# Graph attention on 128 graphs: a new order for the start, the last steps turned by TensorE, outputs six slots behind

**Profile.** One profiled execution on the slowest core, in us unless ns is written; L12 is line 12 of the kernel. 1 busy time (PEld: TensorE's weight loads), 2 busy tenths in 40 slices (PEclk: granted clock), 3 DMA queues, 4 the chain that ended last, 5 costly groups with the idle time before them and its releaser, 6 DMA issues.

```text
span 938.0 us, 27969 instructions
## 1 busy us (share of the span) xinstructions
PE 914.5 (97%) x10436; PEld 701.4 (75%) x10436; DVE 845.5 (90%) x1824; ACT 630.2 (67%) x1546; POOL 640.5 (68%) x1031
## 2 busy tenths in 40 slices
PE   7789999999999999999999999999999999999997
PEld 6567777777777777777777777777777777777764
DVE  6899999999999999999999999999999999999885
ACT  4677676676676676676676676676676676676661
POOL 3587777777777777777677677677677677677641
DMA  5489998899899789889889999889888999898868
GB/s 180 72 145 172 165 160 191 157 176 184 167 165 183 159 176 182 170 164 180 174 148 197 171 164 176 180 154 187 168 169 178 177 150 189 158 181 176 157 102 194
DMA packets 458824, 157.11 MB, mean 167 GB/s; under 512 B 424337, under 2 KB 458641, under 8 KB 458689
## 3 DMA queue, kind: packets, MB, share of 16 engines
q1 hardware_dynamic: 457792, 155.12, 86.1%
q0 software_dynamic: 96, 0.20, 0.1%
q10 hardware_dynamic: 800, 0.00, 0.0%
HBM read 29.82 MB, written 25.17 MB: 59 GB/s over the span
## 4 chain that ended last, share of the span: by engine, by line
PE 91%; DVE 4%; DMA 1%; ACT 1%; issue 1%; SPq 1%; POOL 0%; DVEq 0%; POOLq 0%; ACTq 0%
PE ps_proj L238 76%; PE ps_scores L861 7%; PE ps_ctx L889 2%; PE ps_ctx L891 2%; PE ps_ctx L893 2%; DMA p_turned<-p_half 1%; PE ps_ctx L817 1%; ACT ps_scores L492 1%; DVE w_lo L571 1%; DVE qk_lo L619 1%; DVE p_half L645 0%; DMA c_turned<-h_half 0%; DVE masked L633 0%; DVE neg_max L639 0%; SPq L274 0%
## 5 line engine op out<-in xcount | busy, mean ns | idle before, releaser
L238 PE MATMUL ps_proj<-h_turned,w_hi 128*128 128x256 f16 x2298 | 383.4, 273 | 7.0 <-DVE qk_lo L619 4.1
L238 PE MATMUL ps_proj<-h_turned,w_lo 128*128 128x256 f16 x1149 | 313.2, 273 | 0.0
L477 ACT ACTIVATE qk_hi<-ps_proj,b_up 128x256 f16<-128x256 f32 x383 | 180.8, 474 | 112.5 <-PE ps_proj L238 112.5
L238 PEld LDWEIGHTS ps_proj<-h_turned,w_hi 128*128 128x128 f16 x2298 | 215.8, 98 | 32.5 <-issue 5.8
L492 ACT ACTIVATE ps_scores<-masked,neg_max 128x128 f32<-128x128 f32 x762 | 230.6, 359 | 1.1 <-DVE neg_max L639 0.9
L379 POOL CAST c_half<-context 128x384 f16<-128x384 f32 x124 | 63.6, 513 | 204.5 <-DVE context L663 204.5
L619 DVE SCALAR_TENSOR_TENSOR qk_lo<-ps_proj,b_up,qk_hi 128x256 f16<-128x256 f32 x383 | 182.4, 477 | 18.7 <-ACT qk_hi L477 17.2
L238 PE MATMUL ps_proj<-w_hi,c_turned 128*128 128x384 f16 x768 | 187.3, 326 | 1.3 <-DMA c_turned<-h_half 1.3
L238 PE MATMUL ps_proj<-w_hi,h_turned 128*128 128x384 f16 x756 | 185.0, 327 | 0.8 <-DVE qk_lo L619 0.8
L484 ACT ACTIVATE v_hi<-ps_proj 128x384 f16<-128x384 f32 x126 | 62.2, 494 | 158.3 <-PE ps_proj L238 158.3
L419 POOL TENSOR_TENSOR resid<-x_in,out_bias 128x384 f32<-128x384 f32 x128 | 127.9, 999 | 10.3
(11 more groups left out here) (93 smaller groups left out, 1605.1 us busy)
## 6 DMA issues: line engine op xcount, KB each, us to landing
x_in<-in_x_dram SPq DMA_DIRECT2D x63, 384.0 KB, 3.9
out_dram<-y_out SPq DMA_DIRECT2D x63, 384.0 KB, 3.3
p_turned<-p_half SPq DMA_TRANSPOSE x129, 4.6
adj_in<-in_adj_dram SPq DMA_DIRECT2D x64, 32.0 KB, 3.2
h_turned<-h_half SPq DMA_TRANSPOSE x126, 3.6
c_turned<-c_half SPq DMA_TRANSPOSE x124, 2.9
w_raw<-in_L_gnn_Wq_dram SPq DMA_DIRECT2D x1, 576.0 KB, 5.4
w_raw<-in_L_gnn_Wv_dram SPq DMA_DIRECT2D x1, 576.0 KB, 8.1
```

Source lines behind the costliest of these rows:

```text
L238: last = nc.tensor.matmul(o, w, m, start=start and i == 0, stop=stop and i == len(pairs) - 1)
L477: nc.scalar.activation(qk_hi[:, (k // 2) % 2, a, c, :], chunk_bank(k, c)[:, 0:PAIR], ACT.Identity, bias=b_up[:, a, c:c + 1]).then_inc(s_ch ...
```

**Starting point.**

| what | value |
|---|---|
| time, median of 3 (lowest, highest) | 941.54 us (940.28, 941.75) |
| time of the profiled execution | 939.82 us |
| its span | 938.0 us |
| granted TensorE clock | 1.00 |
| PE busy | 914.5 us (97%) |
| DVE busy | 845.5 us (90%) |
| POOL busy | 640.5 us (68%) |
| ACT busy | 630.2 us (67%) |
| chain that ended last, PE's share | 91% |

**Computes.**

```python
# x (128, 128, 384) float32, adj (128, 128, 128) bool; 6 heads of 64
def reference(x, adj, Wq, bq, Wk, bk, Wv, bv, Wf, bf):
    h = jnp.maximum(_layernorm(x, axis=-1), 0.0)
    q = _heads(h @ Wq + bq)
    k = _heads(h @ Wk + bk)
    v = _heads(h @ Wv + bv)
    scores = jnp.einsum('bhqd,bhkd->bhqk', q, k) / np.sqrt(HEAD_SIZE)
    probs = jax.nn.softmax(scores + jnp.where(adj, 0.0, NEG)[:, None], axis=-1)
    ctx = jnp.einsum('bhqk,bhkd->bhqd', probs, v)
    return x + ctx @ Wf + bf
```

**Change tried.** The output projection of a graph comes 6 slots after its softmax slot, not 8, and its store 8 slots, not 10. In the start the calls on ACT, DVE and PE are in another order, the warm-up is split up, and the last two chunks of graph pair 0's K use each other's PSUM bank. In the end the last probabilities, and the contexts of the last two graphs, are turned by TensorE into PSUM and copied or split from there by ACT and DVE, not turned by DMA; `turn_p(B - 3)` is issued before `turn_c(B - 5)`. The variance step and the sign of the mean are computed on GpSimd. The diff without declarations:

```diff
 TURN_BEHIND = 3
-OUT_BEHIND = 8
-STORE_BEHIND = 10
+OUT_BEHIND = 6
+STORE_BEHIND = 8
 C_RING = 6
...
         first_turned = [ps_scores[1][:, 1, 0:C * S], ps_proj[1][:, 0:C * S]]
+        last_turned = ps_scores[0][:, :, :].bitcast(F16)
+        late_turned = [ps_scores[1][:, j, 0:C * S] for j in range(2)]
         peak_sum = [ps_scores[0][:, 0, 0:1], ps_scores[0][:, 1, 0:1], ps_scores[1][:, 0, 0:1], ps_ctx[:, 0:1]]
...
                 return ps_scores[1][:, 1, :]
+            if k == 1 and c > 0:
+                return proj_bank(k - PROJ_AHEAD, C - c)
             return proj_bank(k - PROJ_AHEAD, c)
...
             def turn_c(t):
-                if t == B - 1:
-                    sp.wait_ge(s_last_c_lo, 1)
-                else:
-                    done(sp, s_c_lo, t)
+                done(sp, s_c_lo, t)
                 done(sp, s_y, t - C_RING)
...
                                            s_p_turned[p % 2], 16)
-
-            def turn_last_p(l):
-                if l == 0:
-                    sp.wait_ge(s_last_p_hi, 2)
-                    done(sp, s_pv, B - 3)
-                else:
-                    sp.wait_ge(s_last_p_lo, 2)
-                sp.dma_start_transpose(p_turned[:, (B - 1) % 2, l, :, :], p_half[:, (B - 1) % 2, l, :]).then_inc(
-                    s_last_p_turned[l], 16)
...
+            turn_p(B - 3)
             turn_c(B - 5)
-            turn_p(B - 3)
             store((LATE - 1) // 2)
...
             turn_c(B - 4)
-            turn_last_p(0)
-            turn_last_p(1)
             store((LATE + 1) // 2)
...
             store((LATE + 3) // 2)
-            turn_c(B - 2)
-            turn_c(B - 1)
             store((LATE + 5) // 2)
-            store((LATE + 7) // 2)
             store_one(B - 2)
...
                                     pattern=[[-1, P]], channel_multiplier=1).then_inc(s_ident, 1)
+            pool.wait_ge(s_ident, 2)
+            nc.gpsimd.tensor_copy(ident_half[:, :], ident[:, :]).then_inc(s_ident, 1)
             nc.gpsimd.memset(sixteenths[:, :], 1.0 / 16).then_inc(s_ones_w, 1)
...
                 done(pool, s_context, t)
-                if t >= B - 4:
+                if t >= LATE_SPLIT:
                     h_turn_landed(pool, t)
...
             def norm_factors(m):
-                col = slice(m % 4, m % 4 + 1)
-                done(pool, s_stats, m)
+                i = m % 4
+                col = slice(i, i + 1)
+                done(pool, s_mean_var, m)
                 done(pool, s_h, m - 4)
+                nc.gpsimd.tensor_scalar(var_eps[:, col], mean_var[:, i, 1:2], H_UP ** -2, EPS * H_UP ** -2, ALU.mult,
+                                        ALU.add).then_inc(s_var_eps, 1)
+                done(pool, s_var_eps, m)
                 if m == 0:
...
                 done(pool, s_rstd, m)
-                nc.gpsimd.tensor_tensor(shift[:, col], neg_mean[:, col], rstd[:, col], ALU.mult).then_inc(s_shift, 1)
+                nc.gpsimd.tensor_scalar(shift[:, col], mean_var[:, i, 0:1], rstd[:, col], -1.0, ALU.mult,
+                                        ALU.mult).then_inc(s_shift, 1)
...
                 i = j % 4
+                done(act, s_rstd, j)
                 done(act, s_shift, j)
...
             matrix_hi(2)
-            chunk(0, 0)
-            chunk(0, 1)
-            chunk(0, 2)
+            for c in range(C):
+                chunk(0, c)
+            matrix_hi(1)
             normalise_x(2)
             normalise_x(3)
-            matrix_hi(1)
             v_high(0)
             v_high(1)
-            chunk(1, 0)
+            for c in range(C):
+                chunk(1, c)
             normalise_x(4)
-            chunk(1, 1)
-            chunk(1, 2)
             for g in range(2):
...
                                      ACT.Copy).then_inc(s_last_p_hi, 1)
-            done(act, s_context, B - 1)
-            h_turn_landed(act, B - 1)
-            nc.scalar.activation(context_half(B - 1)[:, 0, :], context[:, (B - 1) % 2, :],
-                                 ACT.Copy).then_inc(s_last_c_hi, 1)
+            act.wait_ge(s_last_p_turn[0], 1)
+            done(act, s_pv, B - 3)
+            nc.scalar.activation(p_turned[:, last, 0, :, :].rearrange("p h k -> p (h k)"), last_turned[:, 0, 0:HEADS * S],
+                                 ACT.Copy).then_inc(s_last_p_turned[0], 1)
+            for j in range(2):
+                done(act, s_late_turn, j)
+                nc.scalar.activation(c_turned[:, (LATE_TURN + j) % C_RING, 0, :, :],
+                                     late_turned[j].rearrange("p (c t) -> p c t", c=C), ACT.Copy).then_inc(s_late_hi, 1)
...
                 i = m % 4
+                done(dve, s_shift, m - 4)
                 if m == 0:
...
                 nc.vector.bn_aggr(mean_var[:, i, :], stats[:, i, :]).then_inc(s_mean_var, 1)
-
-            def moments_out(m):
-                i = m % 4
-                done(dve, s_shift, m - 4)
-                done(dve, s_mean_var, m)
-                nc.vector.tensor_scalar(var_eps[:, i:i + 1], mean_var[:, i, 1:2], H_UP ** -2, EPS * H_UP ** -2,
-                                        ALU.mult, ALU.add)
-                nc.vector.tensor_scalar(neg_mean[:, i:i + 1], mean_var[:, i, 0:1], -1.0, None,
-                                        ALU.mult).then_inc(s_stats, 1)
...
                                         ALU.mult).then_inc(s_context, 1)
+
+            def late_low(j):
+                done(dve, s_late_hi, j)
+                ring = (LATE_TURN + j) % C_RING
+                nc.vector.tensor_tensor(c_turned[:, ring, 1, :, :], late_turned[j].rearrange("p (c t) -> p c t", c=C),
+                                        c_turned[:, ring, 0, :, :], ALU.subtract).then_inc(s_late_lo, 1)
...
                     chunk(k, 0)
-                    if has(m):
-                        moments_out(m)
                     chunk(k, 1)
...
                     chunk(k, 0)
-                    if has(m):
-                        moments_out(m)
                     if has(g):
...
             moments(0)
-            moments_out(0)
             moments(1)
-            moments_out(1)
             matrix_peak(0)
...
                                     apply_absolute_value=True).then_inc(s_b_peak, 1)
+            first_low(0)
             scales(0, 0)
+            first_low(1)
             matrix_peak(2)
-            first_low(0)
-            first_low(1)
             up_bias(0)
...
             matrix_peak(1)
+            matrix_lo(2)
+            scales(1, 2)
+            moments(2)
+            moments(3)
+            up_bias(1)
             chunk(0, 0)
-            matrix_lo(2)
-            for m in range(2, 4):
-                moments(m)
-                moments_out(m)
-            scales(1, 2)
+            matrix_lo(1)
             chunk(0, 1)
             chunk(0, 2)
-            up_bias(1)
-            matrix_lo(1)
             v_low(0)
+            moments(4)
             v_low(1)
+            chunk(1, 0)
+            chunk(1, 1)
             nc.vector.scalar_tensor_tensor(score_scale, pow2[:, 0:1], 1.0 / (H_UP * H_UP * D ** 0.5), pow2[:, 1:2],
...
             nc.vector.tensor_tensor(out_bias[:, :], ps_ctx[:, 0:H], bf_rows[:, :], ALU.add).then_inc(s_out_bias, 1)
-            moments(4)
-            moments_out(4)
-            for c in range(C):
-                chunk(1, c)
+            chunk(1, 2)
             moments(5)
-            moments_out(5)
             matrix_peak(3)
...
             normalise(B - 3)
-            for y in range(LATE + 2, LATE + 4):
-                add_residual(y)
+            dve.wait_ge(s_last_p_turn[1], 1)
+            nc.vector.tensor_copy(p_turned[:, last, 1, :, :].rearrange("p h k -> p (h k)"),
+                                  last_turned[:, 1, 0:HEADS * S]).then_inc(s_last_p_turned[1], 1)
+            add_residual(LATE + 2)
             normalise(B - 2)
+            add_residual(LATE + 3)
+            late_low(0)
+            normalise(B - 1)
             add_residual(LATE + 4)
-            normalise(B - 1)
-            dve.wait_ge(s_last_c_hi, 1)
-            half = context_half(B - 1)
-            nc.vector.tensor_tensor(half[:, 1, :], context[:, (B - 1) % 2, :], half[:, 0, :],
-                                    ALU.subtract).then_inc(s_last_c_lo, 1)
-            add_residual(LATE + 5)
-            for y in range(LATE + 6, B):
+            late_low(1)
+            for y in range(LATE + 5, B):
                 add_residual(y)
...
                 last.then_inc(s_first_turn, 1)
+
+            def turn_last_p(l):
+                if l == 0:
+                    pe.wait_ge(s_last_p_hi, 2)
+                    done(pe, s_p_lo, B - 2)
+                else:
+                    pe.wait_ge(s_last_p_lo, 2)
+                for b in range(HEADS):
+                    last = nc.tensor.transpose(last_turned[:, l, b * S:(b + 1) * S],
+                                               p_half[:, (B - 1) % 2, l, b * S:(b + 1) * S], ident_half[:, :])
```

(72 more changed lines are left out.)

**Outcome.** The kernel now needs 0.51% less time.

The changed kernel took 936.26 us, the median of 5 runs (935.40 to 938.95); the kernel before, timed beside it, took 941.54 us (940.28 to 942.12, 5 runs). The ratio is 0.9949, with a 95% interval of 0.9932 to 0.9966: 5.3 us less, inside the stated range, and three fifths of what was forecast (8.8 us). The profiled executions differ by less: spans of 934.3 and 938.0 us, so 3.7 us.

The account below looks back on a forecast made before the run. TensorE was taken to bound the kernel in the long middle (busy 833.25 of 835 us). Start -4.5, end about -4 and statistics steps -0.3 us summed to about -9 us: 932.7 us, range 929.0 to 937.0.

Parts of the forecast that it names:

- -4.5 us for the start: Start: K's first chunk and slot 0 come earlier, part lost again while VectorE catches up; net -4.5 us.
- about -4 us for the end: End: turns by TensorE save 3.3 and 3.5 us, two more output projections in full slots cost 2.9; net about -4 us.
- The middle doesn't change: Middle, 60 to 895 us: TensorE bounds the kernel, busy 833.25 of 835 us, while VectorE has 66 us to spare.
- slot 0 5 us earlier: Start: the bank rotation no longer makes slot 0 wait for K's last low half; slot 0 about 5 us earlier.
- K's first chunk was to come 3.5 us earlier: Start: with the new order of calls, chunk (1,0) of K comes about 3.5 us earlier.
- The exchange of two banks: Start: the changed bank rotation frees slot 0 from waiting for K's last low half; slot 0 about 5 us earlier.
- the first sum of peaks 1 us earlier: Start: the first sum of peaks goes before the rest of the warm-up, about 1 us.
- The statistics steps lie off the path: Middle: two small statistics steps moved from VectorE to GpSimd lie off the path; 0.3 us gain at most.
- -6.8 us for the turns: End: TensorE instead of DMA turns the last contexts, -3.3 us, and the last probabilities, -3.5 us.
- +2.9 us for the six slots: End: outputs 6 slots behind bring two more 1.46 us output projections into full slots, from a partly waiting end; +2.9 us.
- The rival, an end that other waits hold: End: other waits hold it, 2.9 us come back in full, VectorE eats the start's gain; 944.5 us, chance of slower 0.02.

**Why the forecast was right in direction and too large.**

The main cause of the measured gain is the new order of the start. With the start of before put back alone the kernel took 939.64 us instead of 936.26, and in the traces, with the clock fallen to 0.50 in slot 0 of both, slot 0 began at 31.15 instead of 27.77 us and the last slot came 3.4 us later. K's weights are scaled before the statistics of graphs 2 and 3, its low half ends at 20.94 instead of 25.18 us, and K's last low half, which slot 0 waited for before, is done at 26.67 us, ahead of the turned rows that slot 0 waits for now. The second cause is the end, 2.0 us in the traces (3.81 us less in the end, 1.77 us more in slots 6 and 7); with the old start and everything else changed, the kernel was 1.5 us faster than the one before (939.64 against 941.11 us). The forecast's -4.5 us for the start and about -4 us for the end stand against these -3.4 and -2.0 us.

Term by term:

- **The middle doesn't change: right.** From 60 to 895 us TensorE was busy 833.25 of 835 us before and 834.41 after, and from slot 8 to the last both kernels kept the same pace to 0.01 us. VectorE's relief bought nothing.
- **The start, forecast at -4.5 us, with slot 0 5 us earlier: the mechanism right, the size off.** Slot 0 came 2.93 us earlier in the traces (27.77 against 30.70 us). K's first chunk was to come 3.5 us earlier and came 2.7, because TensorE was at other work until then. What then ended the wait was something that the forecast had not priced: the turned rows of graph 3, which land at 27.68 us. The exchange of two banks, on which the 5 us rested, freed nothing by itself: the low half that it takes out of the wait was done by 26.67 us. The forecast also had the first sum of peaks 1 us earlier; VectorE read it at 10.36 us against 10.19, since behind 6 warm-up products instead of 16 the first turn took 0.87 instead of 0.49 us. In another execution of the same start, with the end turned by DMA, that turn took 0.52 us, the sum was read at 9.30 us and slot 0 began at 26.61 us. So the term is worth about 1 us where the first products run fast, and it was lost in the trace of the changed kernel.
- **The statistics steps lie off the path, forecast at -0.3 us: not so in the start, and of no worth in the middle.** They stand in the chain that ends in graph 3's turned rows. With them back on VectorE alone the kernel took 933.71 us, slot 0 began at 26.66 us and the span was 932.0 instead of 934.3 us. About 1.1 us of that is TensorE's clock. Of the 1.1 us at slot 0 about 0.5 is the longer chain behind the low half of Q's matrix; the rest lies ahead of it, where TensorE's first products also ran faster in that execution, and whose it is stays open. One step of 0.18 us took 1.22 us, until the end of VectorE's 1.42 us product with two inputs in SBUF; with that product held back by a wait it took 0.19 us, and a GpSimd subtraction took the delay in its place (1.90 instead of 0.91 us). The Trainium skill, page "SBUF — State Buffer", section "SBUF: two separate sides", says that VectorE and GpSimd share one pair of ports as an exclusive lock for a whole instruction, also when VectorE reads two inputs from SBUF and GpSimd reads SBUF. These traces agree with that rule, by the times just given.
- **TensorE's clock was not in the sum.** It fell to 0.50 behind a pause of 2.12 us, and 27 products took 4.75 instead of 3.11 us. With five calls of products without a result put into the pause the clock stayed at 1.00 and the span was 933.2 instead of 934.3 us: 1.1 us. The Trainium skill, page "TensorE: Matmul & The Clock Gate", Part 1, says that the engine is slow by default and that activity lifts the throttle; the run with the kept clock agrees. The trace of before, on which the forecast rests, had its clock at 1.00 and took 939.82 us, less than each of the five runs timed beside the changed kernel (940.28 to 942.12). The clock accounts for a part of that: of the 28 runs of before that were timed beside the experiments, the 9 with a mean granted clock of 0.999 or 1.0 have a median of 940.52 us, the 19 with a lower one 941.46 us. The medians differ by 5.3 us and the traces by 3.7; that the clock of before makes up this difference is likely, but no trace of before with a fallen clock was taken, so it is not shown.
- **The end, forecast at -6.8 us for the turns and +2.9 us for the six slots: both wrong, and they half cancel.** The step that failed was to price each latency taken away by its length (3.86 and 3.91 us), without asking how long TensorE was idle for it. In the end of before it waited 1.7 us for turned probabilities and 1.3 us for turned contexts, so no more than 3.0 us could be won. With outputs 8 slots behind, turning by TensorE shortened the end by 0.9 us, from 29.38 to 28.47: TensorE's idle time fell from 8.10 to 6.54 us, as a wait of 2.1 us for VectorE's context took the place of the one for the probabilities, and its work rose by 0.65 us. And the six slots were no cost: they lengthened slots 6 and 7 by 1.9 us, not by the 2.9 us of the two projections, and shortened the end by 2.9 us. They took work out of an end in which TensorE was the limit, not waits. That the net comes out at half of the forecast is two errors of opposite sign, not a good estimate.
- **The rival, an end that other waits hold (944.5 us), did not come true, but its waits are there.** VectorE's row maxima and contexts stand in the changed kernel's chain from 912.70 to 919.14 us, and TensorE waited 2.1 us for them; the end was shorter by 3.8 us all the same. With DMA turning the last operands and outputs 6 slots behind the kernel took 942.98 us, but by other waits: 8.1 us for three contexts turned by DMA, in an order of calls that put the last mixings behind projections that waited.

**What to carry to other kernels.**

Before a latency is booked as gain, look up how long the bounding engine is idle for it and what it still has to do beside it; only its idle time can be won. Two changes at a pipeline's end can be worth something else together than apart, so undo them one at a time, and look whether the order of calls still fits when one is undone. When an engine is moved work because it has room on average, look at the start and the end by themselves: a step of 0.2 us stood in the chain of the first slot and was held there for 1.2 us, and a pause of 2 us in TensorE's work could cost another 1.1 us in clock. Before a gain of 1 us is read from two traces of a start, see whether TensorE's first products ran alike in both.

**What the runs showed of the hardware.**

- The granted clock of slot 0 did not follow the length of the pause before it alone. It stayed at 1.00 after 2.35 us of idle time in the kernel before, and after 1.92 and 1.71 us in two variants; it fell to 0.50 after 2.12 us in the changed kernel, after 2.18 and 2.19 us in two variants with the same start, and after 2.46 us in the one with the old start. Executions of one kernel differ in it as well: the changed kernel's five timed runs had mean granted clocks of 0.996 to 1.0, and the run at 0.996 took 938.95 us, the one at 1.0 935.40 us.
- TensorE's first products differ in speed between executions of one start: three turning products took 0.52 us in one and 0.87 us in others, and slot 0 began at 26.61 instead of 27.7 to 27.8 us. The granted clock of the profile reads 1.00 there in both, so only the durations show it.
- A clock that falls in the end costs as much as one in the start: in the kernel with the old start it was 0.79 and 0.87 in two stretches of the end, which took 27.2 us (939.3 - 912.14) instead of 25.57 us.
- A GpSimd instruction on 128x1 elements, 0.18 us by itself, lasted 1.22 us beside a VectorE product that reads two tensors in SBUF, and ended with it; other traces show the same with 1.17 and 1.19 us. VectorE's product is longer beside GpSimd too: in the kernel before it took 2.17 instead of 1.42 us where a GpSimd subtraction of 0.91 us ran beside it, and 2.12 us in the kernel with the old start.
